# Routing of the next block moved ahead by five chunks in the dense stage of a mixture-of-experts kernel

## What was changed

- On GpSimd two scatters are let go per gate or up product; the first three blocks have a late start, and blocks 1 and 2 three per product. The last block's scatters are now also held by these waits.
- The preparation of block i + 1 is spread differently over the chunks: half of a chunk's part stands between its gate and its up product, half behind the up product. Turning x stays in chunk 0, y is made in chunks 1 and 2, turned in 3, and the logits are taken in 4.
- The routing of block i + 1 up to its first 128 rows of entries is done in chunks 4 to 7 of block i, the other entries in chunks 0 to 2 of block i + 1. Block 0 is routed in its own chunks 0 to 3.
- The table of tiles is begun in chunk 2 of the last block instead of chunk 5.

ScalarE's order is changed to match (left out here).

```diff
+            TABLE_AT = 3
...
@@ -408,15 +409,15 @@
 
             @blk.gpsimd
             def _(pool):
-                def body(i, v, paced):
+                def body(i, v, pace, late=0):
 
                     for t in range(TT):
                         pool.wait_ge(dve_ent, TT * i + t + 1)
                         pool.nop(nofuse=True)
                         for k in range(TOPK):
-                            if paced and k % 2 == 0:
-                                chunk = NCH * i + NCH - 2 + (TOPK * t + k) // 4
-                                pool.wait_ge(pe_g if k % 4 == 0 else pe_u, chunk)
+                            if (TOPK * t + k) % pace == 0:
+                                half = (TOPK * t + k) // pace + late
+                                pool.wait_ge(pe_u if half % 2 == 0 else pe_g, NCH * i - 1 + (half + 1) // 2)
                                 pool.nop(nofuse=True)
                             nc.gpsimd.indirect_dma_start(
                                 slots, bass.IndirectOffsetOnAxis(ap=pos[v][:, t, k:k + 1], axis=0),
@@ -427,11 +428,13 @@
                 pool.wait_ge(pool_split, 1)
                 nc.gpsimd.tensor_tensor(sdw[1][:], stage_d[:], sdw[0][:].bitcast(F32), ALU.subtract).then_inc(pool_split, 1)
                 pool.wait_ge(filled, 48)
-                body(0, 0, True)
-                with pool.Fori(0, NBLK // 2 - 1) as g:
-                    body(2 * g + 1, 1, True)
-                    body(2 * g + 2, 0, True)
-                body(NBLK - 1, 1, False)
+                body(0, 0, 2, 8)
+                body(1, 1, 3, 8)
+                body(2, 0, 3, 2)
+                with pool.Fori(1, NBLK // 2 - 1) as g:
+                    body(2 * g + 1, 1, 2)
+                    body(2 * g + 2, 0, 2)
+                body(NBLK - 1, 1, 2)
                 for v in range(2):
                     pool.wait_ge(scattered[v], 16 * TOPK * TT * NBLK // 2)
...
@@ -450,8 +453,10 @@
                 def turn_x(q, k, first):
                     if k == 0:
                         pe.wait_ge(x_ld, 16 * (q + 1))
-                        if not first:
-                            pe.wait_ge(dve_lg, q)
+                        if some(q - 1):
+                            pe.wait_ge(dve_rank, q)
+                        elif not first:
+                            pe.wait_ge(dve_lg, 1)
                     elif k == 1:
                         if not first:
                             pe.wait_ge(act_lt, q)
@@ -465,12 +470,10 @@
                     xt = cols[v]
                     if m == 0:
                         pe.wait_ge(dve_xtl, KC * (q + 1))
-                    elif m == 1:
-                        if not first:
-                            if some(q):
-                                pe.wait_ge(dve_rank, q)
-                    else:
+                    elif m >= 2:
                         pe.wait_ge(act_y, KC * q + m - 1)
+                        if m == 3 and isinstance(q, int) and q == 1:
+                            pe.wait_ge(dve_rank, 1)
                     products(misc[(m + 1) % 2][:], lambda a, k: wt[a][:, k, m * P:(m + 1) * P],
                              lambda b, k: xt[b][:, k, :], range(KC)).then_inc(pe_y, 1)
 
@@ -500,13 +503,12 @@
                         last = nc.tensor.transpose(misc[0][:, t * P:(t + 1) * P], lt[:, t * P:(t + 1) * P], ident[:])
                     last.then_inc(pe_lg, 1)
 
-                def ranks(i, prep):
-
-                    if prep:
-                        pe.wait_ge(dve_xtl, KC * (i + 1) + 3)
-                    else:
-                        pe.wait_ge(dve_lg, NBLK)
-                    pe.wait_ge(dve_mask, i + 1)
+                def ranks(q, held=None):
+
+                    pe.wait_ge(dve_lg, q + 1)
+                    if held is not None:
+                        pe.wait_ge(act_y, held)
+                    pe.wait_ge(dve_mask, q + 1)
                     for t in range(TT + 1):
                         for s in range(min(t + 1, TT)):
                             last = nc.tensor.matmul(misc[0][:, t * E:(t + 1) * E], before[:] if s == t else ones[:], mask[:, s, :],
@@ -551,27 +553,36 @@
                 def body(i, prep, v):
                     for c in range(NCH):
                         gate(i, c, cols[v])
+                        if prep and c == 0:
+                            turn_x(i + 1, 0, False)
+                            turn_x(i + 1, 1, False)
+                        if prep and c in (1, 2):
+                            make_y(i + 1, 2 * (c - 1), False, 1 - v)
+                        if isinstance(i, int) and i == 0 and c == 2:
+                            ranks(0, KC + 2)
+                        if prep and c == 3:
+                            turn_y(i + 1, 0)
+                            turn_y(i + 1, 1)
+                        if prep and c == 4:
+                            route(i + 1, 1 - v)
                         up(i, c, cols[v])
-                        if c == 3:
-                            ranks(i, prep)
-                        if prep and c == NCH - 1:
-                            route(i + 1, 1 - v)
+                        if prep and c == 0:
+                            turn_x(i + 1, 2, False)
+                            turn_x(i + 1, 3, False)
+                        if prep and c in (1, 2):
+                            make_y(i + 1, 2 * (c - 1) + 1, False, 1 - v)
+                        if prep and c == 3:
+                            turn_y(i + 1, 2)
+                            turn_y(i + 1, 3)
+                        if prep and c == 4:
+                            turn_logits(i + 1)
                         if c:
                             down(i, c - 1)
-                        if prep and c in (0, 1):
-                            turn_x(i + 1, 2 * c, False)
-                            turn_x(i + 1, 2 * c + 1, False)
-                        if prep and c in (3, 4):
-                            make_y(i + 1, 2 * (c - 3), False, 1 - v)
-                            make_y(i + 1, 2 * (c - 3) + 1, False, 1 - v)
-                        if prep and c in (5, 6):
-                            turn_y(i + 1, 2 * (c - 5))
-                            turn_y(i + 1, 2 * (c - 5) + 1)
-                        if prep and c == NCH - 1:
-                            turn_logits(i + 1)
-                        if not prep and c == NCH - 2:
+                        if prep and c == NCH - 2:
+                            ranks(i + 1)
+                        if not prep and c == TABLE_AT:
                             size_ranks()
-                        if not prep and c == NCH - 1:
+                        if not prep and c == TABLE_AT + 1:
                             ends()
                     down(i, NCH - 1)
 
...
@@ -728,7 +747,7 @@
                 def by_group(ap):
                     return ap.rearrange("p t (g e) -> p t g e", g=GROUPS)
 
-                def routing(i, g, v):
+                def choose(i, g, v):
 
                     n = [0]
 
@@ -793,8 +812,19 @@
                         dve.wait_ge(scattered[v], 16 * TOPK * TT * g)
                     link(nc.vector.tensor_copy(ent[v][:, :, :, 0], tok[:].unsqueeze(2).to_broadcast([P, TT, TOPK])))
                     link(nc.vector.tensor_scalar(tok[:], tok[:], float(TB), None, ALU.add))
+                    assert n[0] == STEPS_A, n[0]
                     yield
-                    for t in range(TT):
+
+                def entries(i, v, t0, t1):
+
+                    n = [STEPS_A + 5 * t0]
+
+                    def link(ins):
+                        n[0] += 1
+                        ins.then_inc(steps, 1)
+                        dve.wait_ge(steps, STEPS * i + n[0])
+
+                    for t in range(t0, t1):
 
                         link(nc.vector.tensor_tensor(oh[:], iota_e[:].unsqueeze(1).to_broadcast([P, TOPK, E]),
                                                      i8f[:, t, :].unsqueeze(2).to_broadcast([P, TOPK, E]), ALU.is_equal))
@@ -806,33 +836,54 @@
                         nc.vector.tensor_scalar(ent[v][:, t, :, 1].bitcast(F32), v8[:, t, :], rden[:, t:t + 1], None,
                                                 ALU.mult).then_inc(dve_ent, 1)
                         yield
-                    assert n[0] == STEPS, n[0]
-
-
-                pieces_of = {0: 1, 1: 1, 2: 1, 3: 1, 4: 2, 5: 1, 6: 2}
-                pieces_of_last = {0: 2, 1: 1, 3: 3, 4: 3}
+                    assert n[0] == STEPS_A + 5 * t1, n[0]
+
 
                 def body(i, g, prep, v):
-                    pieces = routing(i, g, v)
                     table_parts = make_table()
+                    first = choose(0, 0, 0) if isinstance(i, int) and i == 0 else None
+                    mine = entries(i, v, 1 if first is None else 0, TT)
+                    mine_at = {0: 1, 1: 1, 2: 1} if first is None else {2: 2, 3: 2}
+                    if not prep:
+                        mine_at = {0: 2, 1: 1}
```

(97 more changed lines are left out.)

## The computation

```python
def _route(xf, router_w, e_bias):
    S = xf.shape[0]
    scores = jax.nn.sigmoid(xf @ router_w.T)
    sb = scores + e_bias
    grp = jax.lax.top_k(sb.reshape(S, G, epg), K // TG)[0].sum(-1)
    gidx = jax.lax.top_k(grp, TG)[1]
    gmask = jnp.zeros((S, G), bool).at[jnp.arange(S)[:, None], gidx].set(True)
    emask = jnp.repeat(gmask, epg, axis=1)
    topk_idx = jax.lax.top_k(jnp.where(emask, sb, -jnp.inf), K)[1]
    w = jnp.take_along_axis(scores, topk_idx, axis=1)
    return topk_idx, w / (w.sum(-1, keepdims=True) + 1e-20)

# x: 8 x 1024 rows of 512; 64 experts of width 256, 8 per row; shared width 1024
y = jnp.einsum('blc,oc->blo', x * styles[:, None, :], weight) * dcoefs[:, None, :]
y = jnp.clip(y + bias, -256.0, 256.0)
xf = y.reshape(Bq * Tq, Cq)
shared = jax.nn.silu(xf @ sh_gate_w) * (xf @ sh_up_w) @ sh_down_w
topk_idx, w = _route(xf, router_w, e_bias)
# routed: per expert silu(x @ gate) * (x @ up) @ down, times w, added to the rows
out = x + shared + routed
```

## Baseline

| | us |
|---|---|
| median of three runs (lowest, highest) | 3992.58 (3992.05, 3994.18) |
| profiled execution, its own time | 3993.73 |
| span of the profiled execution | 3992.0 |
| TensorE (PE) busy | 3867.9 (97%) |
| VectorE (DVE) busy | 1654.4 (41%) |
| ScalarE (ACT) busy | 1444.0 (36%) |
| GpSimd (POOL) busy | 1916.5 (48%) |
| last matmul of the first stage starts | 1390.77 |
| first matmul of the second stage starts | 1429.71 |

### Profiler output for the unedited kernel

The page is one execution under the profiler, slowest core; times in us unless marked ns, Lnnn a source line. Parts: engine busy times, 40 slices in busy tenths (PEclk is TensorE's granted clock), DMA queues, the critical chain, the costliest instruction groups (busy, mean ns, idle before and its releaser), DMA issues.

```text
span 3992.0 us, 90448 instructions
## 1 busy us (share of the span) xinstructions
PE 3867.9 (97%) x19160; PEld 3180.6 (80%) x19161; DVE 1654.4 (41%) x3528; ACT 1444.0 (36%) x2807; POOL 1916.5 (48%) x1598
## 2 busy tenths in 40 slices
PE   6999999999999969999999999999999999999997
PEld 5888888888888758888888888888888888888875
DVE  4555555555555623333333333333333333333332
ACT  3222222222222223343343343434343443444443
POOL 1333333333333545555555555555554655555554
PEclk8999999999999979999999999999999999999998
DMA  5112211112211146676676676767677777777775
GB/s 177 43 49 59 60 47 43 43 55 64 53 43 43 33 102 111 113 140 115 111 141 113 125 128 113 137 117 137 118 140 134 120 137 138 122 140 140 141 139 112
DMA packets 372970, 408.94 MB, mean 102 GB/s; under 512 B 192457, under 2 KB 227409, under 8 KB 372881
## 3 DMA queue, kind: packets, MB, share of 16 engines
q0 software_dynamic: 135872, 280.60, 39.4%
q1 hardware_dynamic: 237010, 127.35, 12.5%
HBM read 228.83 MB, written 178.93 MB: 102 GB/s over the span
## 4 chain that ended last, share of the span: by engine, by line
PE 30%; DMA 19%; SPq 8%; issue 6%; POOLq 1%; POOL 0%; ACT 0%; DVE 0%; DVEq 0%; ACTq 0%
PE bank L1156 18%; DMA out_dram<-o_rows,list_s 11%; PE bank L1174 9%; DMA list_g<-slot_list 5%; SPq L1000 5%; PE bank L1147 2%; SPq L1035 2%; DMA raw_d<-in_L_ffn_down_w_dram 2%; PE bank L1165 2%; DMA x_rows<-y_rows,list_g 1%; SPq L1052 1%; POOLq L1000 0%; SPq L1054 0%; DMA list_s<-slot_list 0%; POOL x_rows L1093 0%
## 5 line engine op out<-in xcount | busy, mean ns | idle before, releaser
L1109 POOL DMA_INDIRECT out_dram<-o_rows,list_s x532 | 857.7, 1612 | 623.3 <-issue 313.5
L421 POOL DMA_INDIRECT slot_list<-ent,pos x512 | 498.8, 974 | 858.4 <-PE bank L445 718.4
L1315 DVE TENSOR_TENSOR e_hf<-bank,e_sg 128x256 f32<-128x256 f32 x532 | 225.9, 425 | 1619.1 <-ACT e_sg L1224 1205.5
L1156 PE MATMUL bank<-w_gu_h,x_h 128*128 x2128 | 836.5, 393 | 5.5 <-DVE w_dn_l L30 4.3
L1156 PE MATMUL bank<-w_gu_h,x_l 128*128 x2128 | 834.0, 392 | 0.0
L1156 PE MATMUL bank<-w_gu_l,x_h 128*128 x2128 | 829.3, 390 | 0.0
L1093 POOL DMA_INDIRECT x_rows<-y_rows,list_g x536 | 540.8, 1009 | 558.5 <-issue 317.2
L1224 ACT ACTIVATE e_sg<-bank 128x256 f32<-128x256 f32 x532 | 203.6, 383 | 955.0 <-PE bank L1156 951.0
L1238 ACT ACTIVATE o_rows<-bank,list_s 128x512 f32<-128x512 f32 x532 | 366.8, 690 | 495.1 <-PE bank L1174 417.1
L1156 PEld LDWEIGHTS bank<-w_gu_h,x_h 128*128 128x128 f32 x2128 | 400.4, 188 | 92.9 <-issue 9.3
L1174 PE MATMUL bank<-w_dn_h,e_h_h 128*128 x1064 | 472.2, 444 | 1.6 <-issue 0.5
(11 more groups left out here) (232 smaller groups left out, 5702.6 us busy)
## 6 DMA issues: line engine op xcount, KB each, us to landing
xin<-in_x_dram SPq DMA_DIRECT2D x16, 1024.0 KB, 7.2
y_rows<-yrow SPq DMA_DIRECT2D x64, 256.0 KB, 3.2
stage_d<-in_x_dram SPq DMA_DIRECT2D x16, 1024.0 KB, 7.2
out_dram<-stage_d SPq DMA_DIRECT2D x16, 1024.0 KB, 4.6
raw_gu<-in_L_ffn_gate_w_dram SPq DMA_DIRECT2D x29, 512.0 KB, 4.1
raw_gu<-in_L_ffn_up_w_dram SPq DMA_DIRECT2D x29, 512.0 KB, 6.5
raw_d<-in_L_ffn_down_w_dram SPq DMA_DIRECT2D x29, 512.0 KB, 7.6
list_g<-slot_list SPq DMA_DIRECT2D x536, 1.0 KB
```

The costliest lines, as they stand in the source:

```text
L421: nc.gpsimd.indirect_dma_start(slots, bass.IndirectOffsetOnAxis(ap=pos[v][:, t, k:k + 1], axis=0), ent[v][:, t, k, :], None).then_inc(scat ...
L1109: nc.gpsimd.indirect_dma_start(out, bass.IndirectOffsetOnAxis(ap=ls[u][:, 0:1].bitcast(U32), axis=0), og[u][:], None, compute_op=ALU.add). ...
L1156: last = nc.tensor.matmul(b_gu[u % 2][:], xp[a][:, u % 2, k, :], wgu[b][:, bass.ds(place, 1), k, :].rearrange("p a n -> p (a n)"), start=( ...
L1315: nc.vector.tensor_tensor(hf[:, u % 2, :], b_gu[u % 2][:, H:2 * H], sg[:, u % 2, :], ALU.mult).then_inc(dve_gu, 1)
```

## Expected

TensorE was taken to bound the first stage's blocks, with the gain at the hand-over to the second stage: 3992.6 - 10.7 (earlier stage end) + 0.5 (stalls inside blocks) = 3982.4 us, range 3977 to 3989.

## On the chip

The edit hardly moved the run time (-0.27%).

The changed kernel took 3983.32 us (median of nine runs, 3981.35 to 3991.7) beside 3993.28 us for the kernel before: a ratio of 0.9973, 95% interval 0.9963 to 0.9983. That is 10.0 us less by the medians. The profiled execution was the longest of the nine (3991.7 us, span 3990.0 us), so its whole span says little; its stretches are what is to be compared. In the comparisons under Experiments one of the 23 executions of the kernel before took 19.0 ms and one of the eleven of the last variant 15.3 ms; the ratios leave these two out, the medians do not.

A forecast was written before the change was run, and what follows sets the result against it.

The forecast's parts named there:

- TensorE bounds a block: First stage: TensorE is busy 88.00 us in a block of 88 us and gets the same products in the new order.
- moving the routing shortens none: First stage's blocks: moving routing five chunks ahead shortens no block.
- GpSimd was last and SyncE takes its place: End of first stage: GpSimd's drain ended it at 1412.7; SyncE would end it at 1402.0, 10.7 us earlier.
- the first gate of the last block's scatters: Last block: scatters gated from the last up product of the block before to its own seventh gate product.
- the result additions move 5.7 us nearer to the last product: End of first stage: table ready earlier, so additions and both stores move from 1397.0 to 1391.3, 5.7 us.
- SyncE's way from the additions to the stage's end: End of first stage: SyncE's arrival moves by the additions' whole 5.7 us, from 1407.7 to 1402.0.
- TensorE's loss inside the blocks: First stage's blocks: the tighter order stalls TensorE up to 0.3 us a block, likely 0.5 us in all.
- The stall that was named: First product of y: only a gate product (12 matmuls) covers scaling and subtraction; up to 0.3 us a block.
- the chain behind the stage's end: Table read, weights, lists and first gather before the second stage: stays at 17.0 us.
- The feared case: VectorE late, TensorE waits 1.5 us in each of 15 blocks, 22.5 us: 4004 us; slower by over 0.2%: chance 0.08.

The follow-up runs named there:

- the last variant: The kernel before with the last block's routing and tile table one chunk earlier and block 14's scatters not gated, against the kernel before: 3981.37 us, ratio 0.9984.

## Afterwards

### Why the prediction was right

It forecast 3982.4 us from 3992.6 us, 10.2 us less; 3983.32 us were measured, 10.0 us less than the kernel before had beside it. **The cause of the gain is the end of the first stage.** The stage ends when both GpSimd and SyncE have arrived. Before, GpSimd issued the last block's scatters until 1405.2 and was drained at 1412.7, 22 us after the start of the last matmul; in the changed kernel the last block is routed during the block before, up to its first quarter of entries, GpSimd is drained 9 us before the start of the last matmul, and the stage ends with SyncE, 9.3 us after it. With only the last block's scatters put back late, the stage ended 21.6 us after the last matmul again and the kernel took 1.0016 of the time before (the changed kernel: 0.9973).

- That TensorE bounds a block and that moving the routing shortens none was right. TensorE is busy for 88.00 us of a window of 88 us in both kernels (the prediction calls the window a block; a block takes 83.2 us). That the new order costs nothing at all there was not: blocks without a stall take 83.50 us instead of 83.23 us from result additions to result additions, and the busy time doesn't show it.
- That GpSimd was last and SyncE takes its place was right, and the experiments bear out that the later of the two counts: in the changed kernel the table put back late alone costs 4.9 us after the last matmul, the last block's scatters alone 12.3 us, and both together leave the median where the scatters alone put it (3998.53 against 3998.69 us). One detail was misread: the first gate of the last block's scatters opens with the last but one up product of the block before, not with the last.
- That the result additions move 5.7 us nearer to the last product was right: they start 0.5 us after the start of the last matmul, and started 6.3 us after it, 5.8 us less.
- The first term that was mis-sized is SyncE's way from the additions to the stage's end. The prediction moved it whole, 10.7 us from 1397.0 to 1407.7. It took 8.8 us (1393.9 to 1402.7), since the table's store, no longer beside scatters, landed in 5.7 us and not in 7.6. Measured from the last matmul the gain was 22.0 - 9.3 = 12.7 us, not 10.7.
- The second is TensorE's loss inside the blocks, put at 0.5 us in all: the last matmul came 2.6 us later in this pair of traces. The stall that was named, at the first product of y, is there in every block: two steps of 0.30 to 0.36 us where 0.23 us is usual, about 0.2 us of the 0.27 us by which an unstalled block is longer. Over 14 blocks 0.27 us make 3.8 us, so the count of up to 0.3 us a block was right and the total of 0.5 us was not. Block 0 lasts 1.4 us longer in each of the traces with the new order but one, where it is 3.1 us; it now holds the rank products of two blocks, the last block holds none and is 0.9 us shorter. Against this stand the pauses where TensorE's loop over two blocks begins again, larger with the old order, so that from the additions of block 0 to those of block 14 four executions with the old order (the kernel before and three variants of it) took 1172.8, 1178.3, 1175.6 and 1171.7 us, and four with the new order 1174.6, 1173.3, 1172.8 and 1172.9 us. The net difference is lost in the scatter of the pauses.
- The two misses cancelled: the gain at the stage's end was put 2.0 us too low and the loss before it 2.1 us too low. That the sum came so close is luck.
- That the chain behind the stage's end stays was right: 16.8 us from 1402.7 to the first matmul of the second stage, 17.0 us before.
- What stays open is a part of the measured times that the stage's end does not account for. With the table put back late the stage still ended 7.8 us earlier after the last matmul than in the kernel before, and the time was the same (ratio 0.9998, 0.9988 to 1.0007); with the scatters put back late it ended 0.4 us earlier and the kernel took 0.16% more. The traces show at most 2.4 us of it up to the last matmul (1393.2 at the latest of the two, 1390.8 in the kernel before). Behind it, the second stage took 4.0 us more on the mean of the four traces with the new order than of the four with the old, but the two sets overlap.
- The feared case, VectorE late in most blocks, did not come: no wait of TensorE for VectorE is listed between 100 and 1395 us in the changed kernel.

What the change contains beyond need: in the kernel before, with only the last block's routing and table one chunk earlier and the scatters of block 14 not gated, the stage ended 8.9 us after the last matmul, as early as in the whole change (9.3 us). By the ratio that kernel took 6.4 us less than the kernel before (2.8 to 10.4 us), as TensorE lost 4.1 us in the last block waiting for VectorE. Moving the routing in the other blocks and their gates added nothing to the hand-over. Letting go block 14's scatters alone, with the routing where it was, gained 1.0 us at the stage's end: 32 scatters at 1.26 us and more each need over 40 us from the first entry on, and the last block had 31 us of TensorE's work left at that point.

### What to carry to other kernels

Where a stage ends with a meeting of all engines, list when each arrives and count back from the last: work off the critical path in all other blocks can be on it in the last one. A serial tail (here 32 scatters of 1.26 us) whose input comes late is moved by making that input earlier; loosening the gates before it gained little here (1.0 us). Shortening one arrival pays only down to the next one; here the next was 5 us behind, so the table had to move as well.

### What the runs showed of the hardware

- A 17.5 KB store issued right behind a 1 MB store landed in 5.1 to 5.7 us with no scatters at the end beside it, and in 6.8 to 8.7 us with them. The last scatter, in turn, took 2.2 to 2.7 us from its start to GpSimd's next branch with no store under way and 5.6 to 6.9 us where the 1 MB store had been issued 2.7 to 7.8 us before it.
- GpSimd's drain at the end of a stage took 2.68 us in each of the eight profiles, SyncE's 0.007 us.
- TensorE's loop of two blocks begins with a pause. With the new order it was there in each of the six returns of the changed kernel's trace: 0.74 to 1.34 us between the starts of two matmuls where 0.23 us is the usual step. With the old order only some returns had one, of 1.4 to 2.7 us. The Trainium skill, "Runtime: NRT & Kernel Launch", section "Instruction fetch mechanics", says that a taken branch whose target lies outside the two-page window has to wait for a fetch. That fits the place of the pauses; no run here varied the loop to show it.
- Behind one of these pauses TensorE also ran at the lower clock for a while. In the kernel before, 1.0 us behind the pause of 2.21 us at 820.35, the granted clock was 0.50 from 823.6 to 826.9, the 1.2 GHz level, and matmuls started 0.43 us apart; it stood at 1.00 before. Other pauses of that length had no such stretch behind them (the one of 2.19 us at 317.12, for one), and none of the changed kernel's six had.
- The second stage, the same code in all eight, took 2556.5 to 2570.5 us from its first matmul to the end of the span. A single profile thus can't settle a question of 10 us by its span. The distance between two near events is steadier: from the stage's end to the first matmul of the second stage it took 16.3 to 16.9 us in all eight.
